# Splitting weights into halves: one VectorE operation, or ScalarE in place and a GpSimd subtraction

## The diff under test

ScalarE scales a unit in place in its stage buffer, waits for that, and casts it to the upper half in a second operation. The lower half is made by GpSimd as the difference of the scaled unit and its upper half, one unit ahead of the addition of x1pre and one behind the first norm. VectorE no longer does it.

```diff
@@ block.gpsimd
+            def unit_lo(u):
+                pool.wait_ge(whi_s, u + 1)
+                g.tensor_tensor(wall[:, u, 1, :], stage[u % 4], wall[:, u, 0, :], ALU.subtract).then_inc(wlo_s, 1)
...
                     scatter(e, 0)
+                if i >= 0 and 2 * i < UNITS:
+                    unit_lo(2 * i)
                 if real(a):
                     pool.wait_ge(gated_s, a + 1)
                     pool.wait_ge(x_in[a % 3], 16 * turn(a, 3) + 16)
                     wait(pool, x1_s, a)
                     g.tensor_tensor(x1pre, th, x_sb[a % 3], ALU.add).then_inc(addx_s, 1)
                     norm_pool(pool, mv1, mv1_s, nrm1, ve1_s, rs1_s, mr1_s, nb1_s, x1_s, a)
+                if i >= 0 and 2 * i + 1 < UNITS:
+                    unit_lo(2 * i + 1)
                 if real(e):
                     scatter(e, 1)
@@ block.scalar
             def unit_hi(u):
                 act.wait_ge(w_in[u % 4], 16 * (u // 4) + 16)
-                s_.activation(wall[:, u, 0, :], stage[u % 4], ACT.Copy, scale=WSCALE).then_inc(whi_s, 1)
+                s_.activation(stage[u % 4], stage[u % 4], ACT.Copy, scale=WSCALE).then_inc(wsc_s, 1)
+                act.wait_ge(wsc_s, u + 1)
+                s_.copy(wall[:, u, 0, :], stage[u % 4]).then_inc(whi_s, 1)
@@ block.vector
                     v.reciprocal(rinv[:, :], rsum[:, :]).then_inc(rinv_s, 1)
-                for u in range(max(2 * i, 0), min(2 * i + 2, UNITS)):
-                    dve.wait_ge(whi_s, u + 1)
-                    v.scalar_tensor_tensor(out=wall[:, u, 1, :], in0=stage[u % 4], scalar=WSCALE, in1=wall[:, u, 0, :],
-                                           op0=ALU.mult, op1=ALU.subtract).then_inc(wlo_s, 1)
```

More of the change, by code:

```diff
@@ L259, in build @@
             "pool_k pow_s exp_s rw_s bias_s dk_s set_mm apow_s gm_s wplus_s pad_s")
-        whi_s, wlo_s = sems("whi_s wlo_s")
+        wsc_s, whi_s, wlo_s = sems("wsc_s whi_s wlo_s")
         bp_mm, gate_mm, x2T_mm, sim_mm, cum_mm, lg_mm, aT_mm, rank_mm, qv_mm, hq_mm, pc_mm, x1T_mm = sems(
```

## What the kernel has to compute

```python
x = _layernorm(x + _L0_attn_ref(x, ...))         # gate * exclusive scan
x = _layernorm(x + _L0_xattn_ref(x, ctx_1024, ...))
x = _layernorm(x + _L0_ffn_ref(x, ...))

def _L0_ffn_ref(x, router_w, experts_bias, w1, w3, w2, sw1, sw3, sw2):
    ...
    shared_out = jnp.einsum('tsh,shd->td', jax.nn.silu(sg) * su, sw2)
    rw, sel = jax.lax.top_k(logits, K)           # K = 2 of 8 experts
    ...
    eo = jax.nn.silu(g) * u                      # g, u: rows times w1, w3
    moe_out = jnp.einsum('te,teh,ehd->td', cw, eo, w2)
    return (moe_out + shared_out).reshape(b, l, d)
```

## Baseline

| | before |
|---|---|
| median of 3 runs | 1441.73 us (1440.65 to 1441.78) |
| profiled execution | 1441.73 us |
| its span | 1439.6 us |
| PE busy | 1329.7 us (92%) |
| DVE busy | 866.5 us (60%) |
| ACT busy | 621.0 us (43%) |
| POOL busy | 569.5 us (40%) |

### One profiled run, no edit

One profiled execution on the slowest core, in us unless ns is written; L12 is line 12 of the kernel. 1 busy time (PEld: TensorE's weight loads), 2 busy tenths in 40 slices (PEclk: granted clock), 3 DMA queues, 4 the chain that ended last, 5 costly groups with the idle time before them and its releaser, 6 DMA issues.

```text
span 1439.6 us, 32777 instructions
## 1 busy us (share of the span) xinstructions
PE 1329.7 (92%) x10494; PEld 1121.9 (78%) x10495; DVE 866.5 (60%) x2243; ACT 621.0 (43%) x1103; POOL 569.5 (40%) x826
## 2 busy tenths in 40 slices
PE   2699999999999986799999999999999997999995
PEld 1477777777777775678888888888888886888884
DVE  3577777777777663445454545454454455676767
ACT  0466656665566552233333333333333333444443
POOL 0235656566656654312222222222222233434444
PEclk9799999999999996799999999999999999999998
DMA  7344554455554422423222222222222225555553
GB/s 196 110 139 142 172 170 162 155 175 168 158 160 140 128 75 87 141 49 75 64 68 64 68 64 68 64 68 64 68 64 68 64 76 169 176 166 165 173 158 125
DMA packets 200944, 167.99 MB, mean 117 GB/s; under 512 B 113869, under 2 KB 160723, under 8 KB 200851
## 3 DMA queue, kind: packets, MB, share of 16 engines
q1 hardware_dynamic: 179186, 122.87, 30.7%
q0 software_dynamic: 12960, 35.54, 7.1%
q10 hardware_dynamic: 8704, 8.39, 1.7%
HBM read 83.19 MB, written 64.91 MB: 103 GB/s over the span
## 4 chain that ended last, share of the span: by engine, by line
PE 68%; DVE 8%; POOL 7%; issue 7%; ACT 4%; DMA 3%; SPq 1%; POOLq 0%; ACTq 0%; DVEq 0%
PE ps L1126 36%; PE ps L1183 13%; PE ps L1144 5%; POOL expert_rows L493 3%; PE ps L1013 3%; PE ps L1015 2%; PE ps L1017 2%; DMA expert_rows<-area,posr 2%; DVE area L760 2%; POOL nrm L474 1%; POOL area L507 1%; PE ps L1049 1%; DVE area L857 1%; PE ps L1085 1%; ACT wall L553 1%
## 5 line engine op out<-in xcount | busy, mean ns | idle before, releaser
L1126 PE MATMUL ps<-area,wall 128*128 128x256 f16 x4944 | 566.4, 275 | 18.8 <-DMA area<-x_cols 7.2
L1126 PEld LDWEIGHTS ps<-area,wall 128*128 (+1 forms) x4944 | 485.1, 99 | 84.2 <-issue 17.0
L941 DVE SCALAR_TENSOR_TENSOR area<-area,ps 128x1024 f32<-128x1024 f32 x71 | 86.7, 1221 | 196.4 <-ACT area L662 185.3
L1183 PE MATMUL ps<-wall,area 128*128 x1704 | 197.8, 273 | 4.1 <-issue 2.8
L1183 PEld LDWEIGHTS ps<-wall,area 128*128 128x128 f16 x1704 | 165.2, 98 | 27.8 <-issue 8.7
L530 POOL DMA_INDIRECT expert_out<-area,dest x142 | 139.2, 980 | 80.9 <-POOL dest L525 50.0
L654 ACT CAST area<-area 128x1024 f16<-128x1024 f32 x71 | 74.2, 1045 | 207.6 <-DVE area L935 207.6
L525 POOL TENSOR_TENSOR dest<-second,area 128x2 uint32<-128x2 uint32 x71 | 14.2, 199 | 369.2 <-ACT area L658 333.0
L493 POOL DMA_INDIRECT expert_rows<-area,posr x128 | 128.5, 1004 | 32.5 <-issue 32.5
L938 DVE TENSOR_TENSOR area<-area 128x1024 f16<-128x1024 f32 x71 | 87.0, 1226 | 80.1 <-ACT area L654 80.1
L662 ACT ACTIVATE area<-ps 128x1024 f32<-128x1024 f32 x71 | 72.7, 1024 | 140.9 <-PE ps L1126 140.9
(11 more groups left out here) (155 smaller groups left out, 1979.4 us busy)
## 6 DMA issues: line engine op xcount, KB each, us to landing
area<-expert_out SPq DMA_DIRECT2D x64, 256.0 KB, 4.0
area<-in_wunits SPq DMA_DIRECT2D x54, 256.0 KB, 3.6
area<-in_xT SPq DMA_DIRECT2D x32, 256.0 KB, 2.6
area<-in_x SPq DMA_DIRECT2D x32, 256.0 KB, 2.8
area<-in_cT SPq DMA_DIRECT2D x32, 256.0 KB, 3.3
area<-in_ctxt SPq DMA_DIRECT2D x32, 256.0 KB, 3.0
x_rows<-area SPq DMA_DIRECT2D x32, 256.0 KB
x_cols<-area SPq DMA_DIRECT2D x32, 256.0 KB, 3.2
```

The lines of the kernel that those rows point to most:

```text
L941: v.scalar_tensor_tensor(out=tthg, in0=tthg, scalar=1.0, in1=g_ps, op0=ALU.add, op1=ALU.mult).then_inc(thg_s, 1)
L1126: last = mm(acc_ps[:, hch * TR:(hch + 1) * TR], wunit(e, w * DC + ch, pw, hch * P, (hch + 1) * P), xT[:, at:at + TR], start=ch == 0 and k ...
L1183: last = mm(ty_ps[:, h, :], thT[c.slot(2)][:, pa, at:at + P], wdown(ec, hch, pw), start=hch == 0 and k == 0, stop=hch == HC - 1 and k == 2)
```

## Measured

Run time went up by 2.1%.

The kernel after took 1471.13 us (median of 4 runs, 1470.09 to 1473.51) beside 1441.76 us of the kernel before on the same chip: ratio 1.0208, 95% interval 1.019 to 1.0225, or 29.4 us slower. The forecast was 1485 us with a range of 1466 to 1505.

What follows compares the result with a forecast made beforehand. A loop through ScalarE, TensorE and GpSimd was taken to bound each step of about 15.8 us; the larger path's growth, 1.4 to 1.9 us times 27, gave 38 to 51 us, taken as 43: 1485 us, range 1466 to 1505.

Steps and rivals of the forecast that it cites:

- ScalarE's path: Chain of waits through ScalarE's casts to the tanh and copy of x2T: two more 0.62 us operations add about 1.4 us a step.
- All 27 steps pay: First 450 us: each of the 27 steps preparing two weight units grows by 1.4 to 1.9 us, 38 to 51 us.
- GpSimd's path: GpSimd's addition, second scatter and the norm releasing x2: two added subtractions lengthen it by about 1.65 us a step.
- 1.1 + 1.45 - 0.9: GpSimd per step: first subtraction delays the addition 1.1 us, second delays scatter and norm 1.45, relieved VectorE returns 0.9.
- VectorE gives 0.9 us a step back: VectorE loses 54 operations of 1.06 us and the addition beside them quickens: of 2.3 us the path regains some 0.9.
- The two paths run side by side: ScalarE and GpSimd paths overlap, so a step grows by the larger, not the sum: 1.4 to 1.9 us.

## Afterwards

### Why the forecast was right in direction and about half too large

The main cause of the 29.4 us is ScalarE's second operation per weight unit, which stands ahead of the tanh and of the copy of x2T that TensorE waits for. With that operation alone, the lower halves still on VectorE, the kernel took 1469.1 us, 27.4 us over the kernel before; with GpSimd's subtractions alone it took 1442.7 us, 1.0 us over. With the whole change TensorE's wait for the copy grew from 14.0 to 37.9 us. With the lower halves left out altogether, the two operations took 1459.9 us ahead of the tanh, and the same operations 1420.7 us in a later stretch where ScalarE had been idle, and up to 475 us no product waited for the copy any more. So it is their place that costs, not ScalarE's total work.

**ScalarE's path, forecast as 1.4 us a step: right, slightly large.** The trace has 1.32 us more from the first cast to the tanh (1.04 us before, 2.36 after). Without lower halves the steps grew by 1.1 us (15.7 and 15.9 us to 16.8 and 17.0), so part of the 1.32 filled slack. Over 27 steps the forecast's 1.4 us gives 38 us; with one operation against two, and nothing else different, it was 32.4 us without lower halves, 28.4 with them on GpSimd (1471.1 - 1442.7) and 27.4 with them on VectorE.

**All 27 steps pay: wrong.** The copy of x2T is first made in step 4, and in steps 1 and 2 ScalarE had waited 2.7 and 1.9 us for TensorE ahead of the tanh, which took up part of the added work. The delay was 1.7 us at step 4 and 30.9 us at step 26, so 22 steps paid, 1.33 us each. At the forecast's 1.6 us a step (43 over 27) the five steps up to step 4 should have cost 8 us, and the 22 behind them 35 us instead of 29.2. Each of the two errors is about 6 us of the 14 by which the 43 us was too large.

**GpSimd's path grows by 1.65 us a step and sets the middle and the upper end of the forecast: wrong.** It was 1.1 + 1.45 - 0.9. The subtractions took 1.16 us and not 1.45, a mean over rows of which every other ran beside VectorE and took 1.83 us. The subtraction ahead of the addition of x1pre cost nothing by the time the first norm began: it fell into an idle 0.4 us, the addition behind it took 1.28 us instead of 1.70, and VectorE's statistics followed the addition at once. The second norm took 1.63 us (332.87 to 334.50 us with the subtractions alone) instead of 2.24. In that step, one of the longer ones before (16.0 us, where every other took 15.7), the GpSimd path grew by 0.4 us. With the subtractions alone ScalarE waited for the norm of x2 in 11 steps, 5.6 us in all, where it had not before, and the whole kernel took 1.0 us more.

**VectorE gives 0.9 us a step back: wrong in size.** Leaving its 54 operations out, with one operation on ScalarE, let the expert products start 5.5 us earlier (571.4 us instead of 576.9), 0.2 us a step. The whole kernel became 14.2 us shorter, but the rest of that lies in the later stages, which do without the lower halves as well. The forecast read one step in which VectorE's pair ended 0.54 us behind the addition and took its rate for every step; the addition took 1.70 us in 10 of the 22 steps from 4 to 25 and 1.27 in the others. A part shows as another wait: in five steps before, ScalarE's cast of the rows to be scattered waited for the transfer of earlier rows, 4.4 us in all (0.45 to 1.54 us each), and with no lower halves it never did. With GpSimd's subtractions alone this wait stood in nine steps, 3.8 us in all. The forecast has no term for it.

**The two paths run side by side, so the larger counts: not decided.** The halves of the change cost 27.4 and 1.0 us alone and 29.4 together. With one of them so small, the larger (27.4) and the sum (28.4) lie within 1 us of each other, and the 29.4 is above both.

Luck has a part in the range having held. Its middle came from GpSimd's path, which hardly paid, and the time fell inside because the forecast for ScalarE's path, 38 us, was near it and the range reached down to 24 us.

GpSimd's gain from the quiet VectorE agrees with the Trainium skill, "GPSIMD Engine Reference", section 1 "Specifications", by which GpSimd shares its SBUF interfaces with VectorE and they contend when VectorE's instruction has two SBUF inputs. VectorE's operation that left had two such inputs; beside it the addition took up to 1.81 us, and without it 1.26 to 1.28 us in every step.

### What to carry to other kernels

Price an added operation by what the next engine waits for behind it in the same program, not by the engine's busy share: ScalarE was busy 43% of the time, and 1.3 us a step ahead of one copy cost 27 us, while all 2.5 us of casting a step, moved to a stretch where ScalarE was idle, took 6.8 us less than 1.0 us of it ahead of the copy (1420.7 us against 1427.5). When work moves between two engines that slow each other, take both durations from rows in which the other was quiet, and read the norms and additions behind it too. Read the price over several steps and count those of the fill separately, as the first steps of a pipeline wait for other things. When a run leaves work out, look stage by stage at where its time went: of the 14.2 us that the missing lower halves gave, only 5.5 stood in the stage that makes them.

### What the runs showed of the hardware that was not expected

In the kernel after, two dependent ScalarE operations of 0.62 us follow each other at 0.65 us (337.15 to 337.80), and two independent ones at 0.53 us (337.80 to 338.33). A wait for the operation just ahead therefore cost about 0.12 us, and the second operation itself the most.

In a few steps TensorE's granted clock fell behind the longer wait for the copy. Windows of the kernel after by step (from:to, us, busy us of PE, PEld, DVE, ACT and POOL, granted clock, DMA share, GB/s):

```profile
268.20:286.50 18.30, 16.19 (x94) 11.92 (x93) 10.76 (x41) 11.27 (x27) 12.30 (x17) 1.00 0.45 151
286.50:305.20 18.70, 16.46 (x99) 13.24 (x100) 11.21 (x49) 11.05 (x27) 11.47 (x16) 0.91 0.40 134
305.20:322.50 17.30, 16.10 (x94) 11.89 (x92) 9.27 (x40) 11.05 (x26) 12.29 (x17) 1.00 0.52 160
```

In the first of these steps TensorE waited 1.18 us for an input that ScalarE writes (284.28), behind a cast of rows that had waited 0.94 us for the transfer of earlier rows. The next step began with 1.73 us of waiting for the copy (288.03); part of it then ran at 1.2 GHz instead of 2.4 (a granted clock of 0.50 from 290 to 292 us), and it took 18.7 us where most take 17.0. There are two such steps after (286 and 461 us), three where the two operations stand alone (100, 254 and 390 us) and two with them and no lower halves (215 and 369 us). In the kernel before, in the two others with one operation and in the two with the operations at other places, no window of 2 us between 70 and 520 us was below 1.00. By the steps' lengths that is about 3.4 us of the 29.4, an estimate (2 x 1.7). The Trainium skill, "TensorE: Matmul & The Clock Gate", Part 1, says that the gate has only these two rates and that an idle TensorE falls to the lower; the trace agrees, as the fall comes behind TensorE's waits. That the waits caused it was not tried by itself.
